# Second attention layer: stacks of the first set by TensorE, row maxima of two heads in one operation, row scores a fixed distance ahead

## The chip, the cores and the metric

One Trainium2 chip, all 8 cores. Each core takes one batch element (512 tokens of 128 features) with all weights. The metric is the device time in microseconds of the slowest core.

## The reference

Two layers, each an attention and a feed-forward part with modulated layer norms (adaLN). What matters here is the second layer's attention (differential, causal; 16 score heads of 8 features, 8 value heads of 16):

```python
q = (x @ Wq.T).reshape(B, S, 2 * H, hd).transpose(0, 2, 1, 3) * scaling
k = (x @ Wk.T).reshape(B, S, 2 * H, hd).transpose(0, 2, 1, 3)
v = (x @ Wv.T).reshape(B, S, H, 2 * hd).transpose(0, 2, 1, 3)
scores = jnp.nan_to_num(jnp.einsum('bhqd,bhkd->bhqk', q, k))
causal = jnp.triu(jnp.full((S, S), -jnp.inf, dtype=scores.dtype), 1)
attn = jax.nn.softmax(scores + causal, axis=-1).reshape(B, H, 2, S, S)
w = attn[:, :, 0] - lam * attn[:, :, 1]
o = jnp.einsum('bhqk,bhkd->bhqd', w, v)
o = o * jax.lax.rsqrt(jnp.mean(o * o, axis=-1, keepdims=True) + EPS) * (1.0 - LAMBDA_INIT)
```

## The kernel before, in words

The program is written by hand, engine by engine: each of the five engines has its own list of instructions (SyncE issues the DMAs), in order, with explicit semaphore waits. There is no scheduler; the order on each engine is the order of the Python loops. The parts are `front`, `heads0` (first attention), `moe`, `proj1` (end of the experts, layer norm, projections of the second attention), `heads1` (its scores and values) and `tail`.

**Splitting and stacking.** q and k are float32, TensorE multiplies bfloat16. So q and k are each cut into three bfloat16 parts (`split_part` on ScalarE, L411, and `split_rest` on VectorE, L404), and for each head the products of parts are put one below the other: `qs` and `ks` hold, for each of 16 heads, 48 rows (`KC`) of stacked parts by 512 tokens. A head's 8 rows lie scattered over the partitions, so the stacks are made by DMA: `send_parts` writes the parts to DRAM (L269), `load_stack` reads them back in the stacked order (L262), three DMAs for each of q and k, first for the four heads of set 0 (`first_in`), then for the other twelve (`others_in`). `pe.wait_ge(first_in...)` stands ahead of the first row score, `pe.wait_ge(others_in...)` ahead of the first one of set 1.

**heads1.** The heads go in four sets of four. A set needs two passes of scores. *Row scores* (L1407): 16 matmuls, for 4 heads and 4 blocks of 128 query rows, over 128, 256, 384 or 512 keys (causal), into one of four banks (2 to 5). VectorE takes each row's maximum (`row_maxima`, L1481), one custom operation per matmul, which adds the causal mask from `band1` and reduces; it then waits in line for the next. When the 16 are done, `negatives` copies them into a padded tile (L1489), TensorE turns it (`turn_maxima`, L1414), VectorE negates it (L1492) and places it in rows 64 to 67 of `qs` (L1495), so that the second pass subtracts the maximum inside the matmul. *Key scores* (L1423, mask L1424): 16 units, key block by head, into banks 0 and 1 in turn; ScalarE takes the exponential of each (L1584), TensorE weighs the values with them (`weigh_values`, L1435, bank 7), ScalarE copies the sums of the set before out of bank 7 in its fourth step (L1574).

TensorE's order is written out: all 16 row scores of set 0, three warm matmuls, the turning of set 0, four warm ones; then for each set g and step s of 16: two or one row scores of set g + 1, the key score s, and at fixed steps the weighing of a key block (s = 1, 5, 9, 13) and at s = 11 the turning of set g + 1:

```python
for _ in range(min(2 - s % 2, UNITS - m)):
    row_scores(g + 1, m)
    m += 1
key_scores(g, s)
```

`row_scores` waits until the bank's maximum of four before is taken (`m1_used`), `key_scores` at u = 0 until the maxima are placed (`m1_placed`), and else until ScalarE has read the bank of two before (`e1_used`). `keep_warm(n, bank)` (L223) issues n matmuls of 512 columns whose result isn't used; 28 of them stand between the projections and the first row score. In the expert part before `proj1`, and in `tail`, nothing is touched. GpSimd in `proj1` fills the ones of the values, the padded tile and `band1` (L1348 to L1351).

Of the kernel before, what the change touches and what calls it, by code (L numbers as in the profile page):

```python
# [21 lines left out]
F32 = mybir.dt.float32  # L22
# [19 lines left out]
KM = 64  # L42
STACK_GROUPS = ((0, 3), (3 * DH, 2), (5 * DH, 1))
HID = 512
# [21 lines left out]
WARM = {"front": 4, "norm": 13, "ht": 4, "head": 6, "head_sb": 3, "o": 12, "stack": 28, "maxima": 7, "placed": 4}  # L66
# [8 lines left out]
def build(nc, a, out):  # L75
    with ExitStack() as ctx:
# [76 lines left out]
        bank = [ctx.enter_context(nc.psum_tensor(f"bank{i}", [P, S], F32)) for i in range(8)]  # L153
# [85 lines left out]
        first_in = {n: sem(f"{n}_first_in") for n in ("q", "k", "q1", "k1")}  # L239
# [39 lines left out]
        def front_sp(sp):  # L279
# [19 lines left out]
            load_stacks(sp, "")  # L299
# [107 lines left out]
        def split_part(act, name, i, dve, acts):  # L407
# [4 lines left out]
                           ).then_inc(acts.sem, acts.one(f"{name}_{i}"))  # L412

# [870 lines left out]
        def lsb(name, shape, dt=F32):  # L1284
# [4 lines left out]
        row_max1, max_pad1 = lsb("row_max1", [P, GH, NB]), lsb("max_pad1", [P, NB, P], BF16)  # L1289
        band1 = lsb("band1", [P, S], BF16)  # L1290
# [10 lines left out]
        x3_bias, out_tok = lsb("x3_bias", [P, NB, D]), lsb("out_tok", [P, NB, D])  # L1301
        last_scope.close()
# [3 lines left out]
                      "k_r1", "q_r2", "k_r2")  # L1306
        d_act = Steps("d_act", "d_log", "d_rstd", "q_1", "k_1", "q_2", "k_2", "q_3", "k_3", "v")
        d_pe = Steps("d_pe", "y_turn", "d_turn", "q", "k", "v")
        d_pool = Steps("d_pool", "val_ones", "max_pad", "band_zero", "band_low")
        load_last = sem("load_last")  # L1310

        def proj1_sp(sp):
# [5 lines left out]
            load_stacks(sp, "1")  # L1318

        def proj1_v(v):  # L1320
# [20 lines left out]
            for i in range(1, 3):  # L1341
                split_rest(v, "q", i, d_dve, d_act)
                split_rest(v, "k", i, d_dve, d_act)

        def proj1_g(g):

            g.wait_ge(d_dve.sem, d_dve.at(f"y_{NB - 1}"))
            nc.gpsimd.memset(val1[:, :, :, DV:2 * DV], 1.0).then_inc(d_pool.sem, d_pool.one("val_ones"))  # L1348
            nc.gpsimd.memset(max_pad1[:, :, :], 0.0).then_inc(d_pool.sem, d_pool.one("max_pad"))
            nc.gpsimd.memset(band1[:, 0:S - P], 0.0).then_inc(d_pool.sem, d_pool.one("band_zero"))  # L1350
            nc.gpsimd.tensor_copy(band1[:, S - P:], mask_low).then_inc(d_pool.sem, d_pool.one("band_low"))  # L1351

        def proj1_a(act):
# [4 lines left out]
            act.wait_ge(d_pe.sem, d_pe.at("v"))  # L1358
# [32 lines left out]
        def heads1_t(pe):  # L1391
# [55 lines left out]
            for m in range(UNITS):  # L1447
                row_scores(0, m)
# [374 lines left out]
```

## Time and profile before

| | us |
|---|---|
| median of 3 runs (356.81, 357.67, 372.4) | 357.67 |
| profiled execution | 356.88 |
| span of its slowest core, 7 | 355.1 |
| spans of the eight cores | 349.3 to 355.1 |
| busy in the span: TensorE | 315.4 |
| VectorE | 242.0 |
| ScalarE | 152.1 |
| GpSimd | 83.8 |

The span runs from the first to the last instruction of a core; the profiled execution's own time is 1.8 us longer. Busy time is a sum over all stages. Times in the trace count from the span's start; the second layer's projections lie at 260 to 263, its attention at 264 to 330 and the tail behind it.

### The profile page before, as it was taken

Reading aid. Unit: us, or ns where it says so; the run is one execution under the profiler, and the core shown is the slowest. Engines: PE = TensorE matmul, PEld = TensorE weight load, DVE = VectorE, ACT = ScalarE, POOL = GpSimd, SP = SyncE. Lnnn points to the kernel's source line nnn. Section 1 sums busy time; section 2 is a strip of 40 time slices with the busy share of each in tenths; the row PEclk is TensorE's granted clock in tenths of the full one; section 3 lists DMA queues with packets and bytes.
Section 4 is the critical chain, followed back from the end, with each engine's and each line's share of the span. In section 5 each row is a group of like instructions: output and inputs, shape, how many; then the busy total and the mean of one; then the engine's idle time right before and its main releaser. Section 6 shows DMA issues by size and latency. Waiting matters only on the chain.

```text
span 355.1 us, 5688 instructions; the slowest of 8 cores (349.3 to 355.1 us)
## 1 busy us (share of the span) xinstructions
PE 315.4 (89%) x2189; PEld 171.0 (48%) x2189; DVE 242.0 (68%) x657; ACT 152.1 (43%) x299; POOL 83.8 (24%) x85
## 2 busy tenths in 40 slices
PE   2866989999999999997979999999894888887993
PEld 1353545764576457654635444444441234333553
DVE  3876998767886788634635667889861888854443
ACT  2671104334433443443523676787340056656120
POOL 6606617225622663230350000000100000000000
PEclk9997999999999999998999699999999599999898
DMA  7643700122002201220100052000123400000001
GB/s 170 213 139 107 182 8 0 31 48 73 4 30 61 61 0 31 61 59 3 30 2 0 0 184 57 0 3 0 48 70 109 100 1 2 0 2 1 3 0 30
DMA packets 8694, 17.05 MB, mean 48 GB/s; under 512 B 1177, under 2 KB 4513, under 8 KB 8170
## 3 DMA queue, kind: packets, MB, share of 16 engines
q1 hardware_dynamic: 8666, 16.68, 16.8%
q8 instruction: 17, 0.28, 0.3%
q14 instruction: 11, 0.09, 0.1%
HBM read 14.63 MB, written 2.05 MB: 47 GB/s over the span
## 4 chain that ended last, share of the span: by engine, by line
PE 69%; DVE 16%; ACT 6%; DMA 4%; issue 3%; SPq 1%; POOL 0%; DVEq 0%; ACTq 0%; POOLq 0%
PE bank L647 15%; PE bank L672 5%; PE bank L651 4%; PE bank L609 3%; PE bank L1435 3%; PE bank L1423 3%; PE bank L1230 3%; PE bank L223 3%; DVE row_max L745 3%; PE bank L1231 3%; PE bank L1232 2%; DVE bank L1481 2%; PE bank L1246 2%; PE bank L1244 2%; PE bank L1245 2%
## 5 line engine op out<-in xcount | busy, mean ns | idle before, releaser
L1027 ACT ACTIVATE prob<-bank 128x512 f32<-128x512 f32 x64 | 38.3, 598 | 78.8 <-DVE bank L773 78.5
L647 PE MATMUL bank<-a_lo,pe_hi 128*128 128x128 bf16 (+3 forms) x176 | 46.9, 267 | 0.0
L647 PE MATMUL bank<-a_hi,pe_hi 128*128 128x128 bf16 (+3 forms) x176 | 46.4, 268 | 0.0
L647 PE MATMUL bank<-a_hi,pe_lo 128*128 128x128 bf16 (+3 forms) x176 | 46.1, 266 | 0.0
L745 DVE TENSOR_REDUCE row_max<-bank 128x1 f32<-128x512 f32 x64 | 44.0, 689 | 1.7
L1584 ACT ACTIVATE prob<-bank 128x512 f32<-128x512 f32 (+3 forms) x64 | 25.7, 438 | 33.6 <-PE bank L1424 32.7
L1481 DVE CUSTOM_DVE_ANT_0 bank<-bank,band 128x128 f32<-128x128 f32 (+1 forms) x64 | 29.4, 522 | 12.8 <-PE bank L1407 12.6
L1182 DVE TENSOR_TENSOR hid_lo<-hid,hid_hi 128x512 bf16<-128x512 f32 x40 | 27.4, 690 | 10.4 <-ACT hid_hi L1203 9.9
L773 DVE COPY_PREDICATED bank<-pick,bank 128x128 f32<-128x128 uint32 x64 | 18.6, 291 | 22.2 <-PE bank L647 21.8
L1210 ACT ACTIVATE hid<-bank,up_b 128x512 f32<-128x512 f32 x40 | 26.9, 696 | 15.7 <-PE bank L1232 15.6
L223 PE MATMUL bank<-pe_hi,identb 128*128 128x512 bf16 x119 | 31.0, 407 | 0.0
L739 DVE COPY_PREDICATED bank<-pick,bank 128x128 f32<-128x128 uint32 x64 | 18.4, 289 | 11.6 <-PE bank L622 11.6
L651 PE MATMUL bank<-qs,ks 128*128 128x512 bf16 x64 | 24.6, 385 | 0.2 <-DVE qs L767 0.2
L609 PE MATMUL bank<-ks,qs 128*128 128x512 bf16 x64 | 24.4, 382 | 0.2
L1407 PE MATMUL bank<-ks,qs 128*128 128x128 bf16 (+1 forms) x64 | 18.1, 336 | 6.6 <-issue 5.8
L951 POOL TENSOR_TENSOR a_full<-rot_c,rot_s 128x512 f32<-128x512 f32 x16 | 20.3, 1272 | 12.1 <-DVE rot_s L729 12.1
L647 PEld LDWEIGHTS bank<-a_lo,pe_hi 128*128 128x128 bf16 x176 | 17.5, 100 | 9.0 <-issue 0.3
L1423 PE MATMUL bank<-qs,ks 128*128 128x512 bf16 (+3 forms) x64 | 18.1, 303 | 2.9 <-ACT prob L1584 2.7
L970 POOL TENSOR_TENSOR down_lo<-ring,down_hi 128x512 bf16<-128x512 f32 x10 | 11.6, 1157 | 38.3 <-ACT down_hi L1014 38.3
L956 POOL TENSOR_TENSOR a_lo<-a_full,a_hi 128x512 bf16<-128x512 f32 x16 | 17.9, 1126 | 10.0 <-ACT a_hi L1010 10.0
L1674 POOL TENSOR_TENSOR x_bias<-x_tok,mod_rows 128x512 f32<-128x512 f32 x1 | 1.3, 1262 | 80.5 <-DVE x_tok L1642 80.5
L647 PEld LDWEIGHTS bank<-a_hi,pe_lo 128*128 128x128 bf16 x176 | 17.4, 99 | 4.6 <-issue 0.3
(298 smaller groups left out, 707.7 us busy)
## 6 DMA issues: line engine op xcount, KB each, us to landing
ring<-in_up_w SPq DMA_DIRECT2D x10, 256.0 KB, 2.6
ring<-in_down_w SPq DMA_DIRECT2D x10, 256.0 KB, 2.6
w_all<-w_d SPq DMA_DIRECT2D x2, 1024.0 KB, 6.8
q_d<-part_q SPq DMA_DIRECT2D x6, 128.0 KB, 2.2
k_d<-part_k SPq DMA_DIRECT2D x6, 128.0 KB, 1.9
late<-in_late SPq DMA_DIRECT2D x1, 740.0 KB
qs<-q_d SPq DMA_DIRECT2D x2, 288.0 KB
ks<-k_d SPq DMA_DIRECT2D x2, 288.0 KB
```

The lines of the kernel that those rows point to most:

```text
L223: nc.tensor.matmul(dst[:, :], identb[:, :], pe_hi[:, 0:S], start=True, stop=True)
L609: mm(dst[:, :], q_blk, ks[:, hh, :], start=True, stop=False, skip_group_check=True)
L647: product = mm(out_ap, pe_part[:, table + j0:table + j0 + P], a_part[par][:, h, cols], start=False, stop=last and i == 2, skip_group_check ...
L651: mm(dst[:, :], k_blk, qs[:, hh, :], start=True, stop=False, skip_group_check=True)
L745: ve.tensor_reduce(row_max[:, m // NB, m % NB:m % NB + 1], max_bank_of(n, n_rot + m)[:, :], AX_X, ALU.max).then_inc(max_used, 1)
L951: nc.gpsimd.tensor_tensor(a_full[h][:, :], rot_c[h % 2][:, :], rot_s[h % 2][:, :], ALU.add).then_inc(a_full_ready, 1)
L1027: nc.scalar.activation(prob[jb % 2][:, h, :], exp_bank[u % 2][:, :], ACT.Exp, scale=SCALE).then_inc(exp_used, 1)
L1182: nc.vector.tensor_tensor(hid_lo[i % 2][:, c, :], hid[i % 2][:, c, :], hid_hi[i % 2][:, c, :], ALU.subtract).then_inc(hid_rest, 1)
L1210: nc.scalar.activation(hid[i % 2][:, c, :], bank[c][:, :], ACT.Gelu, bias=up_b[:, EXPERTS[i], c:c + 1]).then_inc(gelu_done, 1)
L1423: mm(dst[:, j0:S], ks[:, hh, j0:j0 + P], qs[:, hh, j0:S], start=True, stop=False, skip_group_check=True)
L1481: ve.tensor_tensor_reduce(out=scores, in0=scores, in1=band1[:, S - w:], scale=1.0, scalar=-3.0e38, op0=ALU.add, op1=ALU.max, accum_out=row ...
L1584: nc.scalar.activation(prob1[jb % 2][:, h, jb * P:S], bank[u % EXP_BANKS][:, jb * P:S], ACT.Exp, scale=SCALE).then_inc(e1_used, 1)
```

## The change

Four things change in the second layer; the first layer stays.

1. The stacks of set 0 are no longer read from DRAM. GpSimd writes selector matrices (`select_heads`: one clear, 12 small copies of the identity's columns) after the experts' end. TensorE multiplies each part of q and k with them as soon as it is cut off (`stack_part`, two matmuls of 512 columns for a part, accumulated over the three parts, one warm matmul behind each part), which gives two heads' 48 stacked rows in a bank. VectorE copies q's heads 0 and 1, ScalarE k's heads 0 and 1, then (after `v`) q's and k's heads 2 and 3 into `qs` and `ks`. SyncE sends all parts as before and loads only the stacks of the other twelve heads. The 28 warm matmuls go, and the three ahead of the first turning.
2. Row scores go in tiles j of two heads (8 per set, 32 in all): two matmuls into two neighbouring banks, then the causal mask added by a matmul into each (`identb` x `mask_low`, 128 columns). The banks 4, 5 and 2, 3 are used in turn.
3. VectorE takes the maxima of both heads in one `tensor_reduce` from the two banks, without a band; `band1` goes. Its maxima are kept for two sets (`row_max1` by n % 2).
4. TensorE's order: tiles 0 to 8, the turning of set 0, tile 9, four warm ones; in the loop a tile at each even step, j = 10 + (16 g + s) / 2, so ten tiles, or one set and two tiles, ahead, and the turning at s = 13. VectorE pads at the end of a set's tiles and negates and places behind the next set's first tile.

The core of the diff:

```diff
-WARM = {... "stack": 28, ...}
+WARM = {... "stack": 1, ...}
-        def load_stacks(queue, tag):
-            for heads, landed in ((slice(0, GH), first_in), (slice(GH, H), others_in)):
+        def load_stacks(queue, tag, sets):
+            for heads, landed in sets:
...
-            load_stacks(sp, "1")
+            load_stacks(sp, "1", ((slice(GH, H), others_in),))
...
+        def select_heads(g, sel, steps):
+            words = sel[:, :, :, :, :].rearrange("p n c i m -> p (n c i m)").bitcast(U32)
+            nc.gpsimd.memset(words, 0).then_inc(steps.sem, steps.one("sel_zero"))
+            g.wait_ge(steps.sem, steps.at("sel_zero"))
+            one_hot = ident[:, :].rearrange("p (d s c e) -> p s c e d", d=DH, s=SETS, c=PAIRS)[:, 0]
+            for i, (row, n) in enumerate(STACK_GROUPS):
+                for r in range(n):
+                    for side, part in ((0, i), (1, r)):
+                        columns = sel[:, side, :, part, :].rearrange("p c (e m) -> p c e m", e=2)
+                        nc.gpsimd.tensor_copy(columns[:, :, :, row + r:row + n * DH:n], one_hot
+                                              ).then_inc(steps.sem, steps.one(f"sel_{i}_{r}_{side}"))
+        def stack_part(pe, name, i, sel, banks_of, acts, steps):
+            pe.wait_ge(acts.sem, acts.at(f"{name}_{i + 1}"))
+            for c in range(PAIRS):
+                mm = nc.tensor.matmul(banks_of[c][:, :], sel[:, "qk".index(name), c, i, :],
+                                      (part_q if name == "q" else part_k)[i][:, :], start=(i == 0), stop=(i == SPLIT - 1))
...
+        def stack_head(copy, name, h, banks_of, steps):
+            row = KM * (h % 2)
+            copy((qs if name == "q" else ks)[0:KC, h, :], banks_of[h // 2][row:row + KC, :]
...
 proj1_v
+            v.wait_ge(d_pe.sem, d_pe.at("q_pair_0"))
+            for h in range(2):
+                stack_head(ve.tensor_copy, "q", h, sel_banks1["q"], d_dve)
 proj1_a
-            act.wait_ge(d_pe.sem, d_pe.at("v"))
+            act.wait_ge(d_pe.sem, d_pe.at("k_pair_0"))
+            for h in range(2):
+                stack_head(nc.scalar.copy, "k", h, sel_banks1["k"], d_act)
             nc.scalar.copy(val1[:, :, :, 0:DV], ...)
+            act.wait_ge(d_pe.sem, d_pe.at("k_pair_1"))
+            for h in range(2, GH):
+                for name in "qk":
+                    stack_head(nc.scalar.copy, name, h, sel_banks1[name], d_act)
 proj1_t
+            pe.wait_ge(d_pool.sem, d_pool.at("sel_2_0_1"))
+            for i in range(SPLIT):
+                for name in "qk":
+                    stack_part(pe, name, i, stack_sel1, sel_banks1[name], d_act, d_pe)
+                    keep_warm(WARM["stack"], bank[3])
 heads1_t
+            def row_scores(j):
+                n, m = j // PAIR_TILES, j % PAIR_TILES
+                heads, ib = (2 * (m // NB), 2 * (m // NB) + 1), m % NB
...
-                if n == 1 and m == 0:
+                if j == PAIR_TILES:
                     pe.wait_ge(others_in["q1"], 16 * SPLIT)
                     pe.wait_ge(others_in["k1"], 16 * SPLIT)
+                wait_from(pe, m1_used, j - 1)
+                dst = [bank[first_max_bank(j) + e] for e in range(2)]
+                for e, h in enumerate(heads):
+                    mm(dst[e][:, 0:w], qs[:, GH * n + h, i0:w], ks[:, GH * n + h, 0:w], start=True, stop=False, ...)
+                for e in range(2):
+                    last = mm(dst[e][:, i0:w], identb[:, :], mask_low, start=False, stop=True, ...)
+                last.then_inc(m1_ready, 1)
...
-            keep_warm(WARM["stack"], bank[7])
-            for m in range(UNITS):
-                row_scores(0, m)
-            keep_warm(WARM["maxima"] // 2, bank[7])
+            for j in range(PAIR_TILES + 1):
+                row_scores(j)
             turn_maxima(0)
+            row_scores(PAIR_TILES + 1)
             keep_warm(WARM["placed"], bank[7])
             for g in range(SETS):
                 for s in range(UNITS):
+                    j = PAIR_TILES + 2 + (UNITS * g + s) // 2
+                    if s % 2 == 0 and j < SETS * PAIR_TILES:
+                        row_scores(j)
+                    if s % 2 == 1 and j % PAIR_TILES == 0 and j <= SETS * PAIR_TILES:
+                        turn_maxima(j // PAIR_TILES - 1)
                     key_scores(g, s)
 heads1_v
+            def row_maxima(j):
+                m, w = j % PAIR_TILES, (j % NB + 1) * P
+                heads = slice(2 * (m // NB), 2 * (m // NB) + 2)
+                first = first_max_bank(j)
+                v.wait_ge(m1_ready, j + 1)
+                scores = banks[:, first * S:(first + 2) * S].rearrange("p (c s) -> p c s", c=2)[:, :, 0:w]
+                ve.tensor_reduce(row_max1[:, j // PAIR_TILES % 2, heads, m % NB], scores, AX_X, ALU.max).then_inc(m1_used, 1)
...
+            for j in range(SETS * PAIR_TILES):
+                row_maxima(j)
+                if j >= PAIR_TILES and j % PAIR_TILES == 0:
+                    negatives(j // PAIR_TILES - 1)
+                if j % PAIR_TILES == PAIR_TILES - 1:
+                    pad_maxima(j // PAIR_TILES)
+            negatives(SETS - 1)
```

## Rows read from the trace of the kernel before

**Rows 1.** Waits, core 7, 262 to 330 us: total, times, longest.
```profile
ACT prob L1584 <- PE bank L1424: 32.7, 22, 19.0
...
PEld bank L1407 <- DVE row_max L1481: 9.3, 19, 0.8
```

**Rows 2.** Timeline, core 7, 265 to 286 us: start, us, engine, line.
```profile
265.63 0.62 ACT L411 CAST part_k<-rest_k 128x512 bf16<-128x512 f32 x1 [0.16 <-DVE rest_k L404]
...
267.23 1.99 SPq L262 DMA_DIRECT2D qs<-q_d  x3
...
271.37 1.99 SPq L262 DMA_DIRECT2D qs<-q_d  x3
...
273.88 6.53 PE L1407 MATMUL bank<-ks,qs 128*128 128x128 bf16 x16 [4.84 <-issue]
...
282.23 1.91 PE L223 MATMUL bank<-pe_hi,identb 128*128 128x512 bf16 x4
...
283.20 0.68 DVE L1495 COPY qs<-neg_max 4x2048 bf16<-4x2048 bf16 x1
...
285.08 0.33 PE L1407 MATMUL bank<-ks,qs 128*128 128x128 bf16 x2 [0.93 <-issue]
...
285.24 0.38 PE L1423 MATMUL bank<-qs,ks 128*128 128x512 bf16 x1
```

**Rows 3.** Timeline, core 2: first issue of the others' stacks, first use, second set.
```profile
268.48 1.87 SPq L262 DMA_DIRECT2D qs<-q_d  x3
...
281.38 0.14 PEld L1407 LDWEIGHTS bank<-ks,qs 128*128 128x128 bf16 x2 [1.51 <-issue]
...
293.12 0.10 PEld L1423 LDWEIGHTS bank<-qs,ks 128*128 128x128 bf16 x1 [0.44 <-DVE qs L1495]
```

**Rows 4.** Windows, core 7: busy per engine, granted clock, DMA share, GB/s.
```profile
275.00:277.00 2.00, 1.73 (x6) 0.52 (x5) 2.00 (x9) 0.00 (x0) 0.00 (x0) 0.50 0.47 123
...
285.00:287.00 2.00, 1.92 (x13) 1.01 (x14) 1.65 (x7) 1.24 (x3) 0.00 (x0) 1.00 0.02 4
```

**Rows 5.** Timeline, core 7: set 1's first key score, and set 2.
```profile
295.43 0.39 PE L1423 MATMUL bank<-qs,ks 128*128 128x512 bf16 x1 [0.21 <-ACT prob L1584]
...
306.42 0.39 PE L1423 MATMUL bank<-qs,ks 128*128 128x512 bf16 x1 [0.21 <-ACT prob L1584]
...
307.87 0.38 PE L1423 MATMUL bank<-qs,ks 128*128 128x512 bf16 x1
...
309.98 0.34 PE L1423 MATMUL bank<-qs,ks 128*128 128x384 bf16 x1 [0.48 <-ACT prob L1584]
...
310.30 1.07 PE L1435 MATMUL bank<-prob,val 128*32 128x512 f32 x8
...
313.25 0.85 PE L1435 MATMUL bank<-prob,val 128*32 128x384 f32 x8
...
314.03 0.39 PE L1407 MATMUL bank<-ks,qs 128*128 128x512 bf16 x1
314.26 0.27 PE L1423 MATMUL bank<-qs,ks 128*128 128x256 bf16 x1
...
314.46 0.70 DVE L1481 CUSTOM_DVE_ANT_0 bank<-bank,band 128x512 f32<-128x512 f32 x1
...
315.25 0.21 DVE L1489 CAST max_pad<-row_max 128x16 bf16<-128x16 f32 x1
...
317.41 0.39 PE L1423 MATMUL bank<-qs,ks 128*128 128x512 bf16 x1 [0.38 <-ACT prob L1584]
```

**Rows 6.** Groups by line, core 7: the nearest operations to the new ones.
```profile
L745 DVE TENSOR_REDUCE row_max<-bank 128x1 f32<-128x512 f32 x64 | 44.0, 689 | 1.7
...
L1524 DVE TENSOR_REDUCE square_sum<-square 128x16 f32<-128x256 f32 x1 | 0.4, 419 | 0.0
...
L1351 POOL COPY band<-masks x1: 283/283/283, 256.2 to 256.2; 128x128 bf16<-128x128 bf16 x1
```

**Rows 7.** Windows, core 2: the first set's start, clock in the third-last column.
```profile
281.40:285.00 3.60, 3.59 (x15) 1.84 (x16) 2.68 (x12) 1.79 (x3) 0.00 (x0) 0.53 0.01 2
```

More of the change, by code:

```diff
@@ L42 @@
 KM = 64
+PAIRS = GH // 2
 STACK_GROUPS = ((0, 3), (3 * DH, 2), (5 * DH, 1))
+SELECTORS = [f"sel_{i}_{r}_{side}" for i, (_, n) in enumerate(STACK_GROUPS) for r in range(n) for side in range(2)]
 HID = 512
@@ L62 @@
 EXPERTS = [NE + i for i in range(NSH)] + list(range(NE))
-WARM = {"front": 4, "norm": 13, "ht": 4, "head": 6, "head_sb": 3, "o": 12, "stack": 28, "maxima": 7, "placed": 4}
+WARM = {"front": 4, "norm": 13, "ht": 4, "head": 6, "head_sb": 3, "o": 12, "stack": 1, "maxima": 7, "placed": 4}
 VEC = ["bq", "u", "v", "bk", "bv", "ln_g", "ln_b", "sb2a", "sb2b"]
@@ L151, in build @@
         head = sb("head", [P, S])
-        bank = [ctx.enter_context(nc.psum_tensor(f"bank{i}", [P, S], F32)) for i in range(8)]
+        banks = ctx.enter_context(nc.psum_tensor("bank", [P, 8 * S], F32))
+        bank = [banks[:, i * S:(i + 1) * S] for i in range(8)]
         front = ExitStack()
@@ L1392, in heads1_t, with stacked @@
             mm = nc.tensor.matmul
[L1394 to L1399 removed]
+            def stacked(h):
+                if h < 2:
+                    pe.wait_ge(d_dve.sem, d_dve.at(f"q_stack_{h}"))
+                else:
+                    pe.wait_ge(d_act.sem, d_act.at(f"q_stack_{h}"))
+                pe.wait_ge(d_act.sem, d_act.at(f"k_stack_{h}"))
+            def row_scores(j):
+                n, m = j // PAIR_TILES, j % PAIR_TILES
+                heads, ib = (2 * (m // NB), 2 * (m // NB) + 1), m % NB
+                i0, w = ib * P, (ib + 1) * P
+                if n == 0 and ib == 0:
+                    for h in heads:
+                        stacked(h)
+                if j == 0:
                     pe.wait_ge(rows_cleared, 1)
+                if j == 1:
                     pe.wait_ge(d_act.sem, d_act.at("v"))
[L1402 removed]
+                if j == PAIR_TILES:
                     pe.wait_ge(others_in["q1"], 16 * SPLIT)
                     pe.wait_ge(others_in["k1"], 16 * SPLIT)
[L1405 to L1408 removed]
+                wait_from(pe, m1_used, j - 1)
+                dst = [bank[first_max_bank(j) + e] for e in range(2)]
+                for e, h in enumerate(heads):
+                    mm(dst[e][:, 0:w], qs[:, GH * n + h, i0:w], ks[:, GH * n + h, 0:w], start=True, stop=False,
+                       skip_group_check=True)
+                for e in range(2):
+                    last = mm(dst[e][:, i0:w], identb[:, :], mask_low, start=False, stop=True, skip_group_check=True)
+                last.then_inc(m1_ready, 1)
             def turn_maxima(n):
@@ L1463, in heads1_t @@
                         weigh_values(g, s // GH - 1)
-                    if s == 11 and g + 1 < SETS:
-                        turn_maxima(g + 1)
                     if g == SETS - 1 and s in (2, 3, 8):
```

71 lines of the change are left out of this document (22 added, 49 removed).

## The prediction

> **What bounds the kernel now.** I read the waits of the second layer's attention first, then the timeline at its start, on two cores, then one whole set of four heads. The waits [rows 1] say that ScalarE stands longest, for key scores, and that TensorE stood 19 times, 9.3 us in sum, for VectorE to give a bank of row scores back. Neither says what sets the end, so I followed the order of time.
>
> At the start [rows 2] the last part of k is cut off at 265.63 to 266.25. SyncE issues the first set's stacks at 267.23, and TensorE's first row score is at 273.88. VectorE takes the set's maxima until about 281.5, places them in qs from 283.20 to 283.88, and still the first row score of the second set, which is queued ahead of the first key score, starts only at 285.08. What ended that wait was no engine: it is the other twelve heads' stacks, issued from 271.37 and usable 13.7 us later. Core 2 shows the same, 268.48 to 281.38, 12.9 us [rows 3]. So the start of the attention has two chains, maxima (ready 283.9) and the large transfer (285.05), and the transfer ends last by 1.2 us. TensorE is at half clock here, 1.2 GHz, after some 4 us without work; at 285 it is back at 2.4 GHz [rows 4].
>
> A set in the steady state is 306.42 to 317.41, 10.99 us [rows 5]. Up to 309.98 TensorE goes at ScalarE's pace (two banks of key scores, and ScalarE's copy of the sums stands in its row); value weighing follows at 310.30; the next at 313.25. Behind that, at 314.03, stands the set's last row score, m = 15. From there the chain is serial: TensorE 0.43 us until VectorE starts (314.46), the last maximum 0.79 until the pad (315.25), and 2.16 for pad, turning, negation, placing, until the next set's first key score. VectorE's own work in a set is about 7.2 + 1.6 us; it stands the rest. So VectorE's throughput doesn't set the period; the lateness of the last row score and the time of the last maximum do.
>
> **The change, part by part.** All of it is made against the profiled execution: 356.88 us, span 355.1, so 1.8 around it, which I leave as it is. The median of the runs is 357.67, 0.8 above; I add the difference to that.
>
> *Selectors on GpSimd*: one clear and 12 copies of 32 elements. The nearest row is a GpSimd copy of 128 elements, 0.28 us [rows 6]: 12 x 0.28 + 0.8 = 4.2 us from 254.9, done at 259.1, needed at 262.6. They are hidden by the layer norm and the projections. At four times that each they'd be done at 269, and would still be covered by the 4.7 us below. Dropping the band's two operations frees nothing that is waited for.
>
> *Stacks by TensorE*: 12 matmuls of 512 columns and 6 warm ones take the place of 28 warm ones. They run as the parts come, the last after 266.25, so about 266.7. Then ScalarE makes two copies of head 0 and 1 (0.62 each by its cast in [rows 2]) while VectorE makes two: row scores can start at 268.0 and not at 273.9. Heads 2 and 3 come by about 271, before they are needed.
>
> *Maxima of set 0*: VectorE's reduction of 512 elements takes 0.69 and of 256 0.42 [rows 6], so 0.27 us per 256 more: tiles of two heads, 256, 512, 768 and 1024 elements, cost 0.42, 0.69, 0.96 and 1.22, 3.29 us for two heads, 6.6 for the set. With 0.5 us of gaps the pad is ready at 275.6, where it was 281.6. This looks like a gain of 6 us. It isn't one, because TensorE's order is row scores 0 to 8, then turning. Row score 8 is the second set's first and waits for the other stacks.
>
> *The large transfer* is issued 4.14 us sooner, at 267.23, since six issues ahead of it go. With 13.7 us [rows 2] it lands at 280.9, with 12.9 [rows 3] at 280.1; I take 280.5, so 4.9 us of the maxima's lead (275.6) are spent waiting, and nothing is done meanwhile. TensorE, idle for 5 us, comes back at 1.2 GHz, as it did after 4 us of idleness at 273.9. Then comes work that used to lie ahead of the landing: row score 8 (512 columns), turning (512), row score 9 (768), four warm matmuls (1.7 us by [rows 2]), row score 10 (1024). A 512-column matmul takes 0.22 at full clock (314.03 to 314.26 [rows 5]) and twice that at half: 0.43 + 0.43 + 0.64 + 1.7 + 0.85 = 4.05. First key score at 284.6; it was at 285.24. Gain 0.6. That is half clock. At full clock VectorE's chain decides (row score 8, its maximum 0.42, negation and placing 1.4) at 2.35 us behind the landing, so with the early landing 282.4, a gain of 2.8. The other end: landing at 280.9 and half clock for 3.6 us into the loop. Core 2 had that [rows 7]: first set from 281.38 to 293.12, 11.7 us, where core 7 took 285.08 to 295.43, 10.35 [rows 2, 3, 5], so 1.4 for it; 0.2 - 1.4 is a loss of 1.2. I take 0.6 less 0.3 for a bit of half clock: **gain 0.3**.
>
> *A set in the loop* (sets 0, 1 and 2, which score the rows of the set after them). Counted from the first key score, with ScalarE's and TensorE's rows of [rows 5]: the two waits on VectorE are gone, but they lay beside ScalarE's. The third row tile (1280 columns, 0.54) stands where two single ones were (0.28): key score 2 at 1.59 for 1.45, so key score 5 at 3.70 for 3.56, weighing 0 at 4.02 for 3.88. Behind it one tile of 768 columns, 0.32, for two of 0.28; the pairs after that are again ScalarE's pace: weighing 1 at 7.01 for 6.83, the last row tile at 7.79 for 7.61. This last tile now is two heads of 512 and two masks, 0.54 until its end for 0.22, and VectorE starts at 8.53 for 8.04. Its reduction of 1024 takes 1.22 + 0.04 for 0.79: pad at 9.79 for 8.83. Then the same 2.16; the first tile of the set after (0.42) fits into the 0.7 us of turning. 11.95 for 10.99. **+0.93 per set**, three sets: **+2.8**. VectorE meanwhile falls from 8.8 to 8.2 us of work per set, and idles about 2.2 us behind tile 4, because tile 5 is queued behind weighing 0: less work on an engine that wasn't full. TensorE gets 16 masks per set, 0.055 each (0.9 us), most of it beside ScalarE. Ends of this term: if a reduction over two banks cost no more than one head's, +0.5 per set; if the four masks on this path didn't overlap at all with what is ahead of them (0.16 each, the 0.39 of a record at 314.03 less its 0.23 until the next start), +1.5. So 1.5 to 4.5 in all.
>
> The Trainium skill's "Perfetto Trace Analysis", section "Optimizing Scalar/DVE Operations", says that larger operations help where the engine is saturated, and that where it isn't, but makes others wait, smaller ones may let work be completed sooner. The rows above are the second case; by the first the time would be that of the rival on VectorE's pace below.
>
> The last set scores no rows: nothing changes there, nor in the tail.
>
> Sum: -0.3 + 2.8 = +2.5. Span 357.6, execution 359.4, median **360.2 us**, 0.7% slower.
>
> **Rivals.**
> 1. *VectorE's pace.* The period falls to what the engines need. For it: the 19 waits of TensorE on VectorE [rows 1], and row scores that no longer come in bursts. Then the bound would be TensorE: 12288 columns of scores at 0.22 per 512 are 5.2 us, the four weighings 2.7 (1.0 for the first [rows 5], the others in proportion to their 384, 256 and 128 columns), turning 0.2, the new masks 0.9, and about 0.7 of waits, 9.7 a set for 10.99: three sets give 3.9, less in the first, 3.5; with the 0.6 of the start -4.1, so 353.5, faster than before. It decides from where the last maximum is done sooner than 8.83 us into the set. Against it: before that last row score TensorE waits for ScalarE, not VectorE.
> 2. *A free start.* The clock is up or comes up at once, and the landing is early: -2.8 + 2.8, 357.7. For it: core 7 was back at full clock at 285 after warm matmuls alone [rows 4]. Against it: row maxima now load TensorE less, and it idles 5 us before the landing.
> 3. *Half clock inside the loop.* It is still low 7 us into set 0: at 1.4 us per 3.6 [rows 3, 7] that is +2.8, and with the sets at their upper end 357.67 + 2.8 + 4.5 - 0.6 = 364.4. For it: fewer warm matmuls; it decides when TensorE's matmuls are still twice as long at the first weighing.
> 4. *The change isn't effective at the start at all*: the copies or selectors come so late that the maxima, not the transfer, end last. From 280.5 back that needs 4.9 us of delay; nothing shows it.
>
> **Numbers.** Forecast 0.60, rival 1 0.16, rival 2 0.13, rival 3 0.09, rival 4 0.02. The range 353.5 to 364.4 reaches to rivals 1 and 3; its own without them is 356.4 to 363.4. What a measurement of this kernel tells from no change is about 2%, 7.2 us: faster 0.04 (rivals 1 and 2 together), slower 0.07 (half of rival 3 and the tail of the forecast), within 2% 0.89.
>
> **What would show it.** Right: first row score near 268; nothing on VectorE between some 276 and 281; TensorE's row score 8 released by no engine, near 280.5; key scores from 284 to 285; sets of 11.8 to 12.0 us; VectorE idle in each set behind tile 4 and the reduction of 1024 at 1.22. Wrong: sets under 11; a first key score before 282; TensorE at half clock at the first weighing; a transfer that still takes until 285.

## The result, and the profile after

The changed kernel takes 360.23 us, the one before 357.19 (medians of 9 runs each); the ratio is 1.0079, with a 95% interval of 1.006 to 1.0098. It is slower by 0.8%, which is clear of the noise, and less than 2%. Executions in a second, slower state of the chip, as the one of 372.4 us of the kernel before, are left out of the ratio. The forecast was 360.2.

The page of the profile after, core 5, the slowest (profiled execution 360.50 us):

```profile
span 358.7 us, 5709 instructions; the slowest of 8 cores (353.5 to 358.7 us)
...
L1542 DVE TENSOR_REDUCE row_max<-bank 128x2 f32<-128x256 f32 (+3 forms) x32 | 25.6, 823 | 20.5 <-PE bank L1472 20.3
```

The 32 reductions are busy for 25.6 us, and VectorE was idle for 20.5 us just ahead of them.

The waits of the changed kernel, core 5, 262 to 335 us: total, times, longest.

```profile
DVE row_max L1542 <- PE bank L1472: 20.3, 16, 6.4
...
PE bank L1469 <- DMA ks<-k_d: 7.3, 1, 7.3
...
PEld bank L1469 <- DVE row_max L1542: 3.8, 7, 0.9
```

What TensorE's weight loads wait for VectorE's maxima fell from 9.3 to 3.8 us [rows 1]. That is what the change aims at, and it bought nothing. In its place VectorE waits 20.3 us for row scores, and TensorE 7.3 us in one piece for a DMA.

The start on core 5, in the timeline (start, us, engine, line, operation, what ended the idle time ahead of it):

```profile
266.28 0.62 ACT L414 CAST part_k<-rest_k 128x512 bf16<-128x512 f32 x1 [0.15 <-DVE rest_k L407]
...
267.38 1.19 ACT L442 CAST ks<-bank 48x512 bf16<-48x512 f32 x2 [0.48 <-PE bank L434]
...
267.88 1.99 SPq L265 DMA_DIRECT2D qs<-q_d  x3
...
268.82 0.27 PE L1469 MATMUL bank<-ks,qs 128*128 128x128 bf16 x2 [1.05 <-ACT ks L442]
...
275.87 0.21 DVE L1548 CAST max_pad<-row_max 128x16 bf16<-128x16 f32 x1
281.89 0.37 PE L1469 MATMUL bank<-ks,qs 128*128 128x128 bf16 x2 [7.33 <-DMA ks<-k_d]
...
283.34 1.91 PE L226 MATMUL bank<-pe_hi,identb 128*128 128x512 bf16 x4
283.69 0.69 DVE L1556 COPY qs<-neg_max 4x2048 bf16<-4x2048 bf16 x1
...
285.05 0.84 PE L1469 MATMUL bank<-ks,qs 128*128 128x384 bf16 x2
...
285.90 0.63 PE L1488 MATMUL bank<-qs,ks 128*128 128x512 bf16 x1
```

The last part of k is cut off at 266.90, the first two heads' k is in `ks` at 268.57, and the first row score starts at 268.82, 0.9 us behind the first issue of the stacks' DMAs instead of 6.7 [rows 2]. The maxima are ready at 275.87. Then nothing happens for 6 us. The transfer of the other twelve heads lands 14.0 us behind its issue, and tile 8, turning, tile 9, the warm matmuls and tile 10 stand between it and the first key score: 4.01 us, at half clock, as the two matmuls of 384 columns in 0.84 us show, which take 0.49 at full clock (309.06 below).

The windows of core 5 (busy time of the engines, then granted clock, DMA share and GB/s) show the clock:

```profile
281.00:284.00 3.00, 2.11 (x14) 1.64 (x15) 1.42 (x3) 0.00 (x0) 0.00 (x0) 0.50 0.00 0
284.00:288.00 4.00, 4.00 (x18) 1.78 (x17) 2.37 (x4) 1.15 (x3) 0.00 (x0) 0.64 0.00 0
288.00:300.00 12.00, 11.01 (x106) 5.53 (x104) 8.29 (x12) 6.80 (x17) 0.00 (x0) 1.00 0.00 1
```

TensorE came back from 7 us without work at 1.2 GHz and rose to 2.4 at about 287.

Set 2 on core 5, the counterpart of the set in [rows 5], same view:

```profile
309.06 0.49 PE L1469 MATMUL bank<-ks,qs 128*128 128x384 bf16 x2
...
309.57 0.38 PE L1488 MATMUL bank<-qs,ks 128*128 128x512 bf16 x1
...
311.11 0.38 PE L1488 MATMUL bank<-qs,ks 128*128 128x512 bf16 x1
...
313.54 1.07 PE L1500 MATMUL bank<-prob,val 128*32 128x512 f32 x8
...
315.08 0.69 DVE L1542 TENSOR_REDUCE row_max<-bank 128x2 f32<-128x512 f32 x1 [2.21 <-PE bank L1472]
...
316.49 0.85 PE L1500 MATMUL bank<-prob,val 128*32 128x384 f32 x8
317.28 0.61 PE L1469 MATMUL bank<-ks,qs 128*128 128x512 bf16 x2
...
318.03 1.23 DVE L1542 TENSOR_REDUCE row_max<-bank 128x2 f32<-128x1024 f32 x1 [1.12 <-PE bank L1472]
...
319.29 0.21 DVE L1548 CAST max_pad<-row_max 128x16 bf16<-128x16 f32 x1
...
321.45 0.39 PE L1488 MATMUL bank<-qs,ks 128*128 128x512 bf16 x1 [0.49 <-DVE qs L1556]
```

Counted from 309.57, with the forecast's times beside them:

| | before [rows 5] | forecast | measured |
|---|---|---|---|
| key score 2 | 1.45 | 1.59 | 1.54 |
| weighing 0 | 3.88 | 4.02 | 3.97 |
| weighing 1 | 6.83 | 7.01 | 6.92 |
| last row score or tile | 7.61 | 7.79 | 7.71 |
| last maximum starts | 8.04 | 8.53 | 8.46 |
| pad | 8.83 | 9.79 | 9.72 |
| next set's first key score | 10.99 | 11.95 | 11.88 |

VectorE idles 2.21 us behind tile 4 of the set, as forecast, and 1.12 us ahead of the last reduction: it has less to do, and the last thing it does is done later.

One row in the layer norm ahead of all this was not forecast. Before, core 7:

```profile
257.72 1.11 DVE L216 TENSOR_SCALAR normed<-x,moments,rstd 128x128 f32<-128x128 f32 x4 [0.61 <-ACT rstd L210]
```

After, core 5, with GpSimd beside it:

```profile
255.76 2.17 POOL L427 CAST stack_sel<-ident 128x32 bf16<-128x32 f32 x12
257.80 1.70 DVE L219 TENSOR_SCALAR normed<-x,moments,rstd 128x128 f32<-128x128 f32 x4 [0.60 <-ACT rstd L213]
257.86 0.52 POOL L1386 MEMSET val<- 128x512 f32 x1
258.32 0.52 POOL L1387 MEMSET max_pad<- 128x512 bf16 x1
```

The four normalizing operations take 1.70 us for 1.11, and they are on the path to q and k.

### The profile page after: what moved, and what is told of

Read it like the earlier page. It is cut to its first block, busy times and chain, and to the rows that moved or that the text cites. A ratio compares the mean times of both kernels' runs of the same rounds, so it can differ in the third digit from the quotient of the medians.

```text
span 358.7 us, 5709 instructions; the slowest of 8 cores (353.5 to 358.7 us)
## 1 busy us (share of the span) xinstructions
PE 314.0 (88%) x2240; PEld 174.1 (49%) x2240; DVE 238.3 (66%) x563; ACT 155.3 (43%) x305; POOL 86.2 (24%) x96
## 4 chain that ended last, share of the span: by engine, by line
PE 68%; DVE 15%; DMA 6%; ACT 6%; issue 2%; SPq 1%; DVEq 0%; ACTq 0%
PE bank L678 14%; PE bank L703 4%; PE bank L682 4%; PE bank L640 3%; DMA ks<-k_d 3%; PE bank L1500 3%; PE bank L1488 2%; PE bank L1263 2%; PE bank L1262 2%; PE bank L1261 2%; DVE row_max L776 2%; PE bank L1469 2%; PE bank L226 2%; PE bank L644 2%; PE bank L621 2%; PE bank L1277 2%
## 5 line engine op out<-in xcount | busy, mean ns | idle before, releaser
L678 PE MATMUL bank<-a_hi,pe_hi 128*128 128x128 bf16 (+3 forms) x176 | 45.6, 264 | 0.0
L1542 DVE TENSOR_REDUCE row_max<-bank 128x2 f32<-128x256 f32 (+3 forms) x32 | 25.6, 823 | 20.5 <-PE bank L1472 20.3
L226 PE MATMUL bank<-pe_hi,identb 128*128 128x512 bf16 x94 | 25.5, 405 | 0.0
L982 POOL TENSOR_TENSOR a_full<-rot_c,rot_s 128x512 f32<-128x512 f32 x16 | 20.3, 1271 | 14.8 <-DVE rot_s L760 14.8
L1469 PE MATMUL bank<-ks,qs 128*128 128x128 bf16 (+3 forms) x64 | 14.7, 314 | 9.9 <-DMA ks<-k_d 7.3
L644 PE MATMUL bank<-pe_hi,a_hi 128*128 128x128 bf16 (+1 forms) x64 | 19.6, 306 | 0.0
```

Source lines behind the costliest of these rows:

```text
L226: nc.tensor.matmul(dst[:, :], identb[:, :], pe_hi[:, 0:S], start=True, stop=True)
L644: mm(dst[:, 0:i0 + P], a_hi[par][:, h, i0:i0 + P], pe_hi[:, S:S + i0 + P], start=False, stop=False, skip_group_check=True)
L678: product = mm(out_ap, pe_part[:, table + j0:table + j0 + P], a_part[par][:, h, cols], start=False, stop=last and i == 2, skip_group_check ...
L1542: ve.tensor_reduce(row_max1[:, j // PAIR_TILES % 2, heads, m % NB], scores, AX_X, ALU.max).then_inc(m1_used, 1)
```

## The experiments

The diffs show the lines that matter of each edit, not the whole of it. All kernels were compared with the one before in rounds on the same chip. Beside the ratio, the table has three numbers that are worked out from the timelines of all eight cores and given as medians over them: from the first issue of the stacks' DMAs (`qs<-q_d`) to the first key score, and from a set's first key score to the next one's, for set 0 and for sets 1 and 2. On some cores the trace lacks the record of a set's first key score; there its start is taken 0.22 us ahead of that key score's mask, which is recorded.

| kernel | median us | ratio to before, 95% interval | issue to key score | set 0 | set 1, set 2 |
|---|---|---|---|---|---|
| before | | | 17.32 | 10.50 | 10.99, 10.99 |
| changed | 360.23 | 1.0079 (1.006 to 1.0098) | 16.60 | 11.17 | 12.07, 11.89 |
| old_loop | 355.29 | 0.9951 (0.993 to 0.9972) | 13.29 | 11.39 | 10.99, 10.98 |
| old_stacks | 364.24 | 1.017 (1.0138 to 1.0202) | 20.99 | 11.18 | 12.07, 11.88 |
| turn_first | 359.62 | 1.0058 (1.0028 to 1.0087) | 15.35 | 12.45 | 12.07, 11.89 |
| turn_first_warm | 359.06 | 1.0028 (1.0001 to 1.0056) | 14.64 | 11.18 | 12.07, 11.89 |
| rows_ahead | 357.94 | 1.0023 (0.9999 to 1.0047) | 16.86 | 10.51 | 11.26, 11.08 |
| two_ops | 359.87 | 1.0088 (1.0056 to 1.012) | 17.02 | 11.16 | 11.86, 11.68 |
| masks_twice | 361.53 | 1.0111 (1.0066 to 1.0156) | 16.91 | 11.61 | 12.56, 12.23 |
| clears_late | 359.74 | 1.0076 (1.0046 to 1.0106) | 16.84 | 11.17 | 12.07, 11.89 |
| before_set1 | 356.36 | 0.9953 (0.9919 to 0.9988) | 16.49 | 10.18 | 10.99, 10.98 |
| new_loop_set1 | 353.51 | 0.9881 (0.9848 to 0.9914) | 10.11 | 11.32 | 12.07, 11.89 |
| old_loop_set1 | 350.65 | 0.9816 (0.9771 to 0.9861) | 11.61 | 10.39 | 10.99, 10.99 |
| new_loop_set1_ahead | 350.41 | 0.9789 (0.9754 to 0.9825) | 10.12 | 10.57 | 11.26, 11.08 |

The kernel before was run with each group of kernels on its own chip, at medians of 357.0, 356.6 and 357.5, so its column is left empty, and ratios are what is compared.

**Which half of the change costs: old_loop.** Stacks of set 0 by TensorE, loop, maxima and band of before.

```diff
-            for j in range(PAIR_TILES + 1):
-                row_scores(j)
+            for m in range(UNITS):
+                row_scores(0, m)
+            keep_warm(WARM["maxima"] // 2, bank[7])
             turn_maxima(0)
```

> The stacks of set 0 by TensorE as in the changed kernel, with the loop of before (single-head row scores, four banks, turning at s = 11). Theory (the loss is in the loop, 0.93 us per set; the start is bound by the large transfer): row maxima of set 0 from 268.8 to 276, placed at about 278, landing of the other stacks near 281.9, first key score about 0.3 us behind it, near 282.2, for 285.24 before. The sets take 10.99 again, the first up to 11.4 at half clock. 0.6 us is lost to GpSimd's clears beside the layer norm, as in the changed kernel. In all 3 us less than before at the start, up to 1.3 given back by half clock: 1.5 to 2.5 us faster than before, ratio about 0.993 to 0.996. Rival (the stacks by TensorE and the start cost the time, the loop is neutral): not faster than before, ratio 1.00 to 1.01.

It is faster than before, ratio 0.9951. In the timeline of core 2 of the experiment, its slowest, the wait for the transfer is the same as in the changed kernel, only the turning and placing no longer stand behind it:

```profile
266.23 1.88 SPq L265 DMA_DIRECT2D qs<-q_d  x3
...
277.04 0.69 DVE L1551 COPY qs<-neg_max 4x2048 bf16<-4x2048 bf16 x1
280.02 0.48 PE L1464 MATMUL bank<-ks,qs 128*128 128x128 bf16 x2 [2.04 <-issue]
280.30 0.63 PE L1480 MATMUL bank<-qs,ks 128*128 128x512 bf16 x1
```

Placed at 277.7, used from 280.3. From issue to key score it is 13.29 us for 17.32; set 0 gives 0.9 back at half clock, and another 0.95 goes to GpSimd's work beside the layer norm (see clears_late). So the stacks by TensorE bring the first key score 4 us nearer in the old order, 1.7 us of that (1.0 to 2.5 by the interval) are left in the time, and the rival falls.

**The other half: old_stacks.** New loop, stacks of set 0 by DMA, 28 warm matmuls.

```diff
-            load_stacks(sp, "1", ((slice(GH, H), others_in),))
+            load_stacks(sp, "1", ((slice(0, GH), first_in), (slice(GH, H), others_in)))
```

> The new loop (two heads per tile, masks by TensorE, ten tiles ahead) with the stacks of set 0 read from DRAM as before, and the 28 warm matmuls. Theory: the other stacks land at 285 as before, but now tile 8, the turning, tile 9, the warm matmuls and tile 10 come behind that landing: first key score near 289, 3.8 us later than before; sets of 11.9 to 12.1 us, three times 0.95 more. 6.5 us slower than before, ratio 1.018. Rival (the loop is neutral): sets under 11.3 and only the 3.8 us of the start, ratio 1.011.

Ratio 1.017, key score 3.7 us later, sets of 12.07 and 11.88. Both terms are as the theory has them. The new loop costs 3.7 us at the start and 2.7 in the sets. In the changed kernel, the 4.14 us by which the transfer starts sooner pay the first of these, and nothing pays the second.

**What stands behind the landing: turn_first and turn_first_warm.** Turning, placing and the warm matmuls of set 0 ahead of tile 8; in the second kernel 12 warm ones.

```diff
-            for j in range(PAIR_TILES + 1):
+            for j in range(PAIR_TILES):
                 row_scores(j)
             turn_maxima(0)
-            row_scores(PAIR_TILES + 1)
             keep_warm(WARM["placed"], bank[7])
+            row_scores(PAIR_TILES)
+            row_scores(PAIR_TILES + 1)
```

> The changed kernel, with the turning of set 0 (and its negation and placing on VectorE) and the four warm matmuls ahead of tile 8, the first that needs the large transfer. Theory: placed near 278, beside the wait for the transfer; behind the landing only tiles 8, 9 and 10 stand ahead of the first key score, 2.0 us at half clock for 4.05: key score 2 us earlier, of which some 0.5 to 1 is given back by half clock in set 0. 1 to 2 us faster than the changed kernel, ratio to before 1.003 to 1.006. Rival (the start is bound by the maxima or by the clock alone): no difference to the changed kernel, 1.008.

Core 3 of turn_first, its slowest, has the maxima placed at 279.8 and the landing at 284.3, and then 1.93 us to the first key score for 4.01:

```profile
279.11 0.69 DVE L1557 COPY qs<-neg_max 4x2048 bf16<-4x2048 bf16 x1
284.33 0.37 PE L1469 MATMUL bank<-ks,qs 128*128 128x128 bf16 x2 [4.50 <-issue]
...
286.26 0.63 PE L1488 MATMUL bank<-qs,ks 128*128 128x512 bf16 x1
```

The windows of the same core say where the 2 us go, into half clock in the set (granted clock 0.50, third-last column):

```profile
284.00:288.00 4.00, 3.67 (x18) 2.17 (x19) 2.08 (x3) 0.96 (x2) 0.00 (x0) 0.50 0.00 0
```

Set 0 takes 12.45 us for 11.17. On the median core all of the 1.25 us that the start gains is given back, and the interval of the ratio overlaps that of the changed kernel.

> The changed kernel with the turning of set 0 ahead of tile 8, as in the run of that name, and 12 warm matmuls instead of 4 behind it, so that TensorE works while it waits for the transfer. Theory (in that run half clock in set 0 gave back 1.1 us: 12.4 us on most cores for 11.2 to 11.6): the clock is at 2.4 GHz, or rises within 2 us, when the first key score comes; set 0 takes 11.2 to 11.7; about 1 us faster than with 4, ratio to before 1.002 to 1.004. Rival (the warm matmuls end behind the landing and delay tile 8, or the clock doesn't rise by them): 1.006 or more.

With 12 warm matmuls in the wait set 0 takes 11.18 us, 1.3 less, and the key score comes 0.7 sooner. The ratio falls to 1.0028, and its interval ends below that of the changed kernel. So half clock at the start costs 1.3 us in that set, where nothing hides it. On two cores, which still waited 2.9 and 3.4 us for the transfer behind the warm matmuls, the clock was low at the first key score all the same, and set 0 took 11.93 and 11.68 us.

**Where the set's time is set: rows_ahead.** Tiles 6 and 8 of each set ahead of the weighing.

```diff
-                    if s % 2 == 0 and j < SETS * PAIR_TILES:
+                    if s % 2 == 0 and s not in (6, 10) and j < SETS * PAIR_TILES:
                         row_scores(j)
...
                     key_scores(g, s)
+                    if s in (5, 9) and j + 1 < SETS * PAIR_TILES:
+                        row_scores(j + 1)
```

> The changed kernel, with the sixth and the eighth tile of each set issued ahead of the weighing (at s = 5 and 9) instead of behind it (s = 6 and 10). Theory (a set ends with last tile, reduction, pad, turning, placing, and the last tile is late because it is queued behind weighing 1): the last reduction starts 0.85 us earlier, VectorE's gap of 2.2 us behind tile 4 shrinks to about 1, sets of 11.0 to 11.2 us for 11.9 to 12.1: 2.5 us faster than the changed kernel, ratio to before 1.000 to 1.003. Rival (the period is set by TensorE's added columns or by ScalarE): sets stay at 11.9, ratio 1.008.

Set 2 of core 7, its slowest, from 308.28 (timeline):

```profile
308.28 0.38 PE L1488 MATMUL bank<-qs,ks 128*128 128x512 bf16 x1
...
315.11 0.59 PE L1469 MATMUL bank<-ks,qs 128*128 128x512 bf16 x2
...
315.75 0.85 PE L1500 MATMUL bank<-prob,val 128*32 128x384 f32 x8
315.85 1.23 DVE L1544 TENSOR_REDUCE row_max<-bank 128x2 f32<-128x1024 f32 x1 [0.23 <-PE bank L1472]
...
317.12 0.21 DVE L1550 CAST max_pad<-row_max 128x16 bf16<-128x16 f32 x1
...
319.36 0.39 PE L1488 MATMUL bank<-qs,ks 128*128 128x512 bf16 x1 [0.49 <-DVE qs L1558]
```

The last maximum starts at 7.57 us for 8.46, and the set takes 11.08 for 11.88: of 0.89 us at the tile 0.80 arrive at the end. TensorE has all its added masks as before, so its columns are not the bound. This edit alone takes back 0.81 us in each of sets 1 and 2 and 0.66 in set 0, 2.3 us in sum; by the ratio, 1.0023 for 1.0079, it is 2.0. Set 1, at 11.26, stays a little above the 11.0 to 11.2 expected. Whether the same move would also shorten the loop of before was not run.

**Grouping against splitting: two_ops.** Two reductions per tile, each behind its own head; TensorE, too, does score, mask, score, mask, so that the first head's bank is ready sooner.

```diff
-                ve.tensor_reduce(row_max1[:, ..., heads, m % NB], scores, AX_X, ALU.max).then_inc(m1_used, 1)
+                for e in range(2):
+                    v.wait_ge(m1_ready, 2 * j + e + 1)
+                    ve.tensor_reduce(row_max1[:, ..., 2 * (m // NB) + e, m % NB:m % NB + 1],
+                                     bank[first + e][:, 0:w], AX_X, ALU.max).then_inc(m1_used, 1)
```

> The changed kernel, with the maxima of a tile taken by two reductions, one per head, each released by its own head's matmul and mask (order: score, mask, score, mask). Theory (VectorE has room; what counts is when the last maximum is done): the first head's reduction of the last tile starts 0.27 us sooner, the second ends 0.2 us sooner than the one of both; sets 11.85 for 12.07, 0.5 us faster than the changed kernel, ratio 1.006. Rival (fewer, larger operations are worth something here): VectorE does 64 reductions for 32, 0.06 to 0.1 us more per tile, sets of 12.1 to 12.5 us, ratio 1.008 to 1.012.

Core 7, its slowest, set 2 (timeline):

```profile
309.20 0.38 PE L1487 MATMUL bank<-qs,ks 128*128 128x512 bf16 x1
...
317.39 1.29 DVE L1540 TENSOR_REDUCE row_max<-bank 128x1 f32<-128x512 f32 x2 [1.00 <-PE bank L1471]
...
318.72 0.21 DVE L1547 CAST max_pad<-row_max 128x16 bf16<-128x16 f32 x1
...
320.88 0.39 PE L1487 MATMUL bank<-qs,ks 128*128 128x512 bf16 x1 [0.49 <-DVE qs L1555]
```

The two reductions take 1.29 us for the 1.23 of one, but begin at 8.19 for 8.46, the pad comes at 9.52 for 9.72, and sets 1 and 2 shrink by 0.21 each. The Trainium skill's "Perfetto Trace Analysis", section "Optimizing Scalar/DVE Operations", says that where VectorE isn't saturated but makes others wait, smaller instructions may let work be completed sooner; the traces agree with it, by 0.21 us per set. As a time it can't be told: the sum, some 0.6 us, is inside the interval.

**What a mask costs: masks_twice.** Each causal mask is added a second time, which leaves every maximum as it is.

```diff
-                for e in range(2):
+                for e in (0, 1, 0, 1):
                     last = mm(dst[e][:, i0:w], identb[:, :], mask_low, start=False, stop=True, ...)
```

> The changed kernel, with every causal mask of the row scores added twice (the second time it changes no maximum), so four mask matmuls per tile instead of two. Theory (a mask costs its 0.055 us of columns, and only those of tiles 4, 6 and 8 of a set are on the path): 0.2 to 0.35 us more per set, 12.2 to 12.3 for 12.07, about 0.9 us slower than the changed kernel, ratio to before 1.010 to 1.011. Rival (a mask matmul into a bank just written waits for it, 0.16 each): 0.7 to 1 us more per set, ratio 1.015.

Core 1, its slowest, set 2 (timeline):

```profile
307.09 0.38 PE L1488 MATMUL bank<-qs,ks 128*128 128x512 bf16 x1
...
315.89 1.23 DVE L1542 TENSOR_REDUCE row_max<-bank 128x2 f32<-128x1024 f32 x1 [1.12 <-PE bank L1472]
```

Sets of 12.56 and 12.23, 0.49 and 0.34 more. In set 2 the last maximum starts at 8.80 us for 8.46, so the whole 0.34 is there by then: six added masks at 0.055, those of the three tiles that I had counted, at the theory's upper end. At 0.16 each they would be 0.96, and the rival falls. Set 1 has the same 0.34, and 0.15 more that the theory missed: there tiles of the set after, with their added masks, stand ahead of the next first key score. If a mask costs the first time what it costs the second, some 0.3 of the 0.90 us by which set 2 grew are masks; that is an estimate.

**GpSimd beside VectorE: clears_late.** The two clears wait for h2.

```diff
+            g.wait_ge(d_dve.sem, d_dve.at("h2"))
             nc.gpsimd.memset(val1[:, :, :, DV:2 * DV], 1.0).then_inc(...)
```

> The changed kernel, with GpSimd's two clears behind the selectors (ones of the values, padded tile) held until h2 is written, so that they don't run beside VectorE's normalization. Theory (they lengthen the four normalizing operations, 1.70 us in sum for 1.11 before, which are on the path): back to 1.1 to 1.2 us, all behind it 0.55 us sooner: 0.5 us faster than the changed kernel, ratio to before about 1.006. Rival (the 0.6 us is chance of one execution): no difference in the traces' 1.70 or in the time.

In the timeline of core 6, its slowest, the normalization is back at its old length:

```profile
256.76 1.12 DVE L219 TENSOR_SCALAR normed<-x,moments,rstd 128x128 f32<-128x128 f32 x4 [0.60 <-ACT rstd L213]
```

The cause of the 1.70 is shown by that. In old_loop, where GpSimd also fills the band in that place, the same four took 2.06. The 0.6 us reach the start of the attention: from the start of VectorE's addition of the experts' sum (`x<-x,bank`) to the first issue of the stacks it is 12.07 us before (median of the eight cores), 12.68 in the changed kernel, 12.19 here and 13.02 in old_loop. Whether they reach the end can't be told by the ratio, 1.0076 (1.0046 to 1.0106).

**The transfer cut in two: before_set1, new_loop_set1, old_loop_set1.** The other twelve heads' stacks in two transfers, set 1 ahead of sets 2 and 3, each waited for where it is first used. In old_loop_set1 GpSimd's clears are late as well.

```diff
-            load_stacks(sp, "1", ((slice(GH, H), others_in),))
+            load_stacks(sp, "1", ((slice(GH, 2 * GH), first_in), (slice(2 * GH, H), others_in)))
...
-                if j == PAIR_TILES:
+                if j in (PAIR_TILES, 2 * PAIR_TILES):
+                    landed = first_in if j == PAIR_TILES else others_in
```

> The kernel before, with nothing of the change, its transfer of the other twelve heads' stacks cut in two, set 1 first. Theory (two chains end at the start, the transfer 1.2 us behind the maxima): the transfer's wait goes, the first key score follows the placing within 0.3 us, or the warm matmuls' end where the clock is low; 1 us sooner at most, sets unchanged; ratio 0.996 to 1.000. Rival (the large transfer alone is the bound of the start): 4 us faster, 0.989.

0.83 us sooner at the key score, 0.3 in set 0, ratio 0.9953, a little more than expected. In the kernel before, the maxima stand right behind the transfer, so the cut is worth only the 1.2 us between the two chains.

> The changed kernel, with the other twelve heads' stacks in two transfers, set 1 first; nothing else. Theory (the 6 us that the maxima of set 0 gain are all spent waiting for the size of that one transfer): set 1 lands near 274, so tile 8 doesn't wait, turning follows the pad at 276, first key score near 279.5 for 284 on the median core, half clock for at most a part; sets 12.07 and 11.89 as they were. 4 to 5.5 us faster than the changed kernel, ratio to before 0.992 to 0.997. Rival (the start isn't worth more than 2 us because the clock gives it back): 1.002 to 1.005.

Core 1, its slowest (timeline):

```profile
268.34 1.99 SPq L265 DMA_DIRECT2D qs<-q_d  x3
...
277.15 1.03 PE L226 MATMUL bank<-pe_hi,identb 128*128 128x512 bf16 x4
277.74 0.69 DVE L1557 COPY qs<-neg_max 4x2048 bf16<-4x2048 bf16 x1
...
278.49 0.39 PE L1489 MATMUL bank<-qs,ks 128*128 128x512 bf16 x1
```

Ratio 0.9881, 1.2% faster than the kernel before and, by the two ratios, 2% faster than the changed one, by one edit in the order of its DMAs. It is more than I expected: the key score comes 10.11 us behind the issue for 16.60. The long wait is gone, and with it half clock, which I had still counted in part: the four warm matmuls take 1.03 us for 1.91. The sets stay at 12.07 and 11.89.

> Stacks of set 0 by TensorE, the loop of before, GpSimd's clears late, and the other twelve heads' stacks in two transfers, set 1 first, sets 2 and 3 behind it, each waited for by the first row score that needs it. Theory (the first key score waits only for the size of the transfer queued ahead): set 1 lands 6.6 us behind its issue, near 274, ahead of the maxima of set 0; these are placed at 277 to 278, first key score at 278 to 279 for 285.24 before and 282 with the large transfer; sets of 10.99 us, half clock for part of the first: 5.5 to 7 us faster than before, ratio 0.980 to 0.985. Rival (the wait is in the latency of a transfer behind others, or sets 2 and 3 now come too late for set 2's row scores near 289): no more gain than with the large transfer alone, 0.993 to 0.995.

Core 3 of old_loop_set1, its slowest (timeline):

```profile
277.67 0.68 DVE L1553 COPY qs<-neg_max 4x2048 bf16<-4x2048 bf16 x1
278.41 0.39 PE L1482 MATMUL bank<-qs,ks 128*128 128x512 bf16 x1 [0.26 <-DVE qs L1553]
```

The key score follows the placing, not a transfer. 350.65 us, ratio 0.9816.

**All edits on the new loop: new_loop_set1_ahead.** Set 1 first, tiles ahead of the weighing, two reductions per tile, clears late.

> The changed kernel with four edits together: set 1's stacks transferred first, the sixth and eighth tile of a set ahead of the weighing, two reductions per tile, GpSimd's clears late. Theory (the terms add: start -5, three sets of 11.0 for 12.0 by both edits, clears 0.5): 8 to 9 us faster than the changed kernel, ratio to before 0.980 to 0.985, level with the loop of before with the same start (0.982). Rival (the loop's edits overlap: with the tiles ahead VectorE is the bound, and two reductions cost): sets of 11.2 to 11.5, ratio 0.985 to 0.990.

350.41 us, ratio 0.9789, a little below the range expected. The start is 10.12 us and the sets are those of rows_ahead, 11.26 and 11.08: with the tiles ahead, the two reductions bring nothing more (the 0.2 us don't add). This kernel and old_loop_set1 both beat the kernel before; their intervals overlap, and which of the two is faster stays open. By the traces the new loop has 1.5 us less at the start and 0.5 more in the sets.

## Why the prediction was right

- *The start gives nothing, because the transfer ends last.* Right in the main: tile 8 waited 7.33 us for it, nothing ran between 276 and 281.9, and the key score came 4.01 us behind the landing for 4.05. The landing was 14.0 us behind the issue on core 5, and from 12.3 to 14.1 on the eight cores, where [rows 2, 3] had given 12.9 to 13.7. From issue to key score the median of the cores gained 0.72 us (17.32 to 16.60) and the mean 0.54, for 0.6; the slowest core of each profile gained nothing (18.01 and 18.02). new_loop_set1 shows that the cause is the one transfer of all twelve heads.
- *Half clock.* Taken as a loss of 0.3 us in set 0; over the cores it came out as a gain of 0.3. Cores at full clock from the first key score took 10.18 us for set 0 before and 11.17 after, 0.99 more. The mean over all cores is 0.48 above that before (four cores at 10.81 to 11.45) and only 0.17 above it after (three at 11.47 to 11.78). The forecast had compared with core 7 of before, which lost nothing to the clock; on core 5 after, the loss was 0.4. Its price on core 2, 1.4 us, was counted from the row score ahead of the first key score; from key score to key score it is 11.45 for 10.19, 1.26, and turn_first and turn_first_warm give 1.3.
- *A set is 0.93 us longer because its last maximum is done later.* Right, in every line of the table above, and in rows_ahead. Sets 1 and 2 grew by 1.08 and 0.90. The 0.18 by which set 1 is above set 2 was missed: the tile that TensorE takes at the first step of set 2 (the third of set 3) stands ahead of that set's first key score, 309.06 to 309.57, after the placing is done at 309.33. Ahead of set 3 no such tile is left.
- *GpSimd's work is hidden.* Missed. The selectors are (3.0 us for the 4.2 forecast), but they push two clears, which ran before the normalization, into it, and this costs 0.6 us on the path, up to the issue of the stacks. The step "they are hidden by the layer norm" asked when the results were needed and not what runs beside them.
- *The sum.* With means over the cores, which can be added: -0.54 for the start, +0.68, +1.08 and +0.90 for the sets, +0.6 for the clears, +2.7 us, for +2.5 forecast and 2.8 by the ratio. The missed 0.6 is in part made up by set 0, which grew less than was forecast. And the forecast added its 2.5 to 357.67, the median of three runs, where nine give 357.19. So that it met 360.23 by 0.03 us is chance: the base was 0.5 too high, the change as much too small.
- *Rival 1* (VectorE's pace) falls by the last maximum, done at 9.72 us into the set for the 8.83 that it had to beat, and by VectorE's 2.21 us of idleness behind tile 4 in sets 1 and 2 (1.7 to 1.8 in set 0). *Rival 2* falls by the landing and the clock, 0.50 on core 5 from the landing to 284, *rival 3* by full clock from 287 on, ahead of the first weighing. *Rival 4* falls by the maxima, ready 6 us ahead of the landing.

The Trainium skill's "SBUF — State Buffer", section "SBUF: two separate sides", says that VectorE and GpSimd have one pair of ports in common, that an operation of VectorE in a two-port mode or one of GpSimd takes it for its whole length, and that the other is blocked meanwhile. The 1.70 us beside the clears and the 1.12 without them agree with it; in which mode the four operations ran, the trace doesn't name.

## What to carry to other kernels

Before you count what a faster stage saves, look for what its result waits beside: here two chains ended 1.2 us apart, so 6 us off the one were worth under 1 us until the other, one transfer for twelve heads, was cut in two. In a loop with a serial end, the time that counts is when the last piece of the feeding work is done; halving the operations of an engine that isn't full can make that later, and moving the last piece ahead of a 0.85 us block of matmuls took back 0.8 of the 0.9 to 1.1 us that the new loop had cost per set. Work that is moved onto an idle engine still runs beside something new.

## What the runs showed of the hardware

- Two clears by GpSimd (0.52 us each) lengthened four SBUF operations of VectorE from 1.11 to 1.70 us, four GpSimd operations in the same place to 2.06.
- A transfer of the stacks of twelve heads (1152 KB) was usable 12.3 to 14.1 us behind its first issue on the eight cores of the changed kernel, one of four heads (384 KB, in new_loop_set1) 7.3 us behind it on core 0, which waited for it, and within 6.8 us on core 7, which did not.
- After 5.8 to 7.4 us without matmuls TensorE came back at a granted clock of 0.50, 1.2 GHz, on all eight cores of the changed kernel. 12 warm matmuls in such a wait took 1.3 us off the set behind it; 4 of them, followed by 2.5 to 4.5 us of nothing (turn_first), did not.
- A reduction over two banks costs what its elements ask for: 1024 elements 1.23 us, two times 512 together 1.29.
